# Rounding feed-forward weights on GpSimd alone, interleaved with their means, in a transformer layer on 8 cores

## The diff under test

GpSimd does the whole rounding: it clamps the piece to plus and minus the mean, multiplies by the inverse mean into an 8-bit integer tile `tint`, and copies this to fp8. The step `p2` on VectorE and ScalarE is gone; only the store of w_down is left as a delayed part. Means of the next weight alternate with rounding of the present one. Credits are given in 9 of 16 steps over all of attention, with the parts 8 steps behind the load, and the parts `p1` and `store` no longer wait for a step without division or residual.

```diff
-        bg = deque()
-        for m in range(2):
-            bg.extend(("mean", m, k) for k in range(32))
+        bg = deque(("mean", 0, k) for k in range(32))
         bg.append(("sum", 0, 0))
         bg.extend(("mod", 0, k) for k in range(24, 48))
-        bg.append(("sum", 1, 0))
         for m in range(2):
-            bg.extend(("tern", m, k) for k in range(32))
-        bg.extend(("mean", 2, k) for k in range(32))
-        bg.append(("sum", 2, 0))
+            for k in range(32):
+                bg.extend((("mean", m + 1, k), ("tern", m, k)))
+            bg.append(("sum", m + 1, 0))
         bg.extend(("tern", 2, k) for k in range(32))
...
-            if kind in ("mean", "p2"):
+            if kind in ("mean", "p1"):
                 held[...] = False
...
-                if when <= step and quiet and part(slot, *what):
+                if when <= step and (quiet or what[0] in ("p1", "store")) and part(slot, *what):
...
-                ps = {"mean": ["mean"], "tern": ["p1", "p2"], "mod": ["mod"],
+                ps = {"mean": ["mean"], "tern": ["p1", "store"][:1 + (m == 2)], "mod": ["mod"],
...
-                    later.append((step + bgs["ahead"] + 3 * i, (p, m, k), i == len(ps) - 1))
+                    later.append((step + bgs["ahead"] + i, (p, m, k),
+                                  i == (0 if kind == "tern" else len(ps) - 1)))
...
-            tick(slot, s, 9 if s % 16 in ((0, 2, 4, 7, 9, 11, 13) if s < 470 else ()) else None)
+            tick(slot, s, 8 if s % 16 in (0, 2, 4, 5, 7, 9, 11, 13, 15) else None)
...
 # ScalarE: the p2 part removed
-                    se.activation(dst, stg[b], AF.Identity, bias=cst[:, 2:3],
-                                  saturate=False).then_inc(stg_free[b], 1)
 # VectorE: the negated mean added, the p2 part removed
+                then(ve.tensor_scalar(ms[:, 3:4], ms[:, 0:1], -1.0, None, ALU.mult))
...
-                    ve.tensor_scalar(dst, stg[b], -RND, None, ALU.add,
-                                     saturate=False).then_inc(stg_free[b], 1)
 # GpSimd, p1
-                    ge.tensor_scalar(stg[b], stg[b], mstat[:, 4 * m + 1:4 * m + 2], RND,
-                                     ALU.mult, ALU.add).then_inc(own_g, 1)
+                    ge.tensor_scalar(stg[b], stg[b], mstat[:, 4 * m:4 * m + 1],
+                                     mstat[:, 4 * m + 3:4 * m + 4], ALU.min,
+                                     ALU.max).then_inc(own_g, 1)
...
-                    ge.tensor_scalar(stg[b], stg[b], RND + 1.0, RND - 1.0, ALU.min,
-                                     ALU.max).then_inc(p1_done, 1)
+                    ge.tensor_scalar(tint, stg[b], mstat[:, 4 * m + 1:4 * m + 2], 1.0, ALU.mult,
+                                     ALU.mult).then_inc(own_g, 1)
...
+                    dst = tdo[k % 2] if m == 2 else (tg, tu)[m][:, k * 1024:(k + 1) * 1024]
+                    ge.tensor_copy(dst, tint, saturate=False).then_inc(stg_free[b], 1)
...
```

More of the change, by code:

```diff
@@ L9 @@
 I32 = mybir.dt.int32
+I8 = mybir.dt.int8
 FP8 = mybir.dt.float8e4
@@ L49, in __init__ @@
         self.stg_uses = [0] * 4
-        self.p1i = {}
         self.make()
@@ L80, in make @@
                               "now": 0}
-        scaled, meaned = set(), set()
+        scaled, placed = set(), set()
         def put(kind, a, b, c, first=False):
@@ L136, in part @@
                     return False
-                self.p1i[(m, k)] = len(self.p1i)
-            if kind == "p2" and (m, k) not in self.p1i:
-                return False
-            if kind in ("mean", "p2"):
+            if kind == "store" and ("p1", m, k) not in placed:
+                return False
+            placed.add((kind, m, k))
+            if kind in ("mean", "p1"):
                 held[self.piece[("mean" if kind == "mean" else "tern", m, k)][0]] = False
@@ L390, in build_nc @@
     macc = at("macc", 206, [128, 96], F32)
+    tint = at("tint", 206.5, [128, 1024], I8)
     mstat = at("mstat", 2.34375, [128, 12], F32)
@@ L517, in build_nc @@
     own_g = sem("own_g")
-    fills, x_normp, q_done, p1_done, xo_done = (
-        sem("fills"), sem("x_normp"), sem("q_done"), sem("p1_done"), sem("xo_done"))
+    fills, x_normp, q_done, xo_done = sem("fills"), sem("x_normp"), sem("q_done"), sem("xo_done")
     cent, aff, siz = sem("cent"), sem("aff"), sem("siz")
@@ L1055, in take_out @@
                 dve.wait_ge(out[J.bank], J.use)
+                then(ve.tensor_scalar(ms[:, 3:4], ms[:, 0:1], -1.0, None, ALU.mult))
+                wait_own()
                 ve.reciprocal(ms[:, 1:2], ms[:, 0:1]).then_inc(scale_done, 1)
@@ L1371, in gpsimd_program @@
         pool, ge = View(nc.gpsimd), nc.gpsimd
-        rows = {"tern": 0, "own": 0, "q": 0}
+        freed = [None]
+        rows = {"own": 0, "q": 0}
         def load_wqk(c):
@@ L1392, in shift_rows @@
                     pool.wait_ge(km_done, c + 1)
-                    pool.wait_ge(p1_done, rows["tern"])
                     pool.wait_ge(q_done, rows["q"])
+                    if freed[0]:
+                        pool.wait_ge(stg_free[freed[0][0]], freed[0][1])
                     ge.tensor_scalar(qz[0][64:65, :], yrt[64:65, :], col[64:65, :], TOP,
@@ L1420, in background @@
                     pool.wait_ge(q_done, rows["q"])
-                    ge.tensor_scalar(stg[b], stg[b], mstat[:, 4 * m + 1:4 * m + 2], RND,
-                                     ALU.mult, ALU.add).then_inc(own_g, 1)
+                    ge.tensor_scalar(stg[b], stg[b], mstat[:, 4 * m:4 * m + 1],
+                                     mstat[:, 4 * m + 3:4 * m + 4], ALU.min,
+                                     ALU.max).then_inc(own_g, 1)
                     rows["own"] += 1
                     pool.wait_ge(own_g, rows["own"])
-                    ge.tensor_scalar(stg[b], stg[b], RND + 1.0, RND - 1.0, ALU.min,
-                                     ALU.max).then_inc(p1_done, 1)
-                    rows["tern"] += 1
+                    if freed[0]:
+                        pool.wait_ge(stg_free[freed[0][0]], freed[0][1])
+                    ge.tensor_scalar(tint, stg[b], mstat[:, 4 * m + 1:4 * m + 2], 1.0, ALU.mult,
+                                     ALU.mult).then_inc(own_g, 1)
+                    rows["own"] += 1
+                    if m == 2 and k >= 2:
+                        pool.wait_ge(d_td[k % 2], 16 * (k // 2))
+                    pool.wait_ge(pe_turn, 32)
+                    if m == 1:
+                        pool.wait_ge(mod_done, 48)
+                    pool.wait_ge(own_g, rows["own"])
+                    dst = tdo[k % 2] if m == 2 else (tg, tu)[m][:, k * 1024:(k + 1) * 1024]
+                    ge.tensor_copy(dst, tint, saturate=False).then_inc(stg_free[b], 1)
+                    freed[0] = (b, use)
         def between(slot):
@@ L1532, in background @@
             for kind, m, k in plan.parts[slot]:
-                if kind == "p2" and m == 2:
+                if kind == "store":
                     b, use = plan.piece[("tern", m, k)]
```

## The program it belongs to

```python
def _weight_quant(w):
    scale = 1.0 / jnp.clip(jnp.mean(jnp.abs(w)), 1e-05)
    wq = jnp.clip(jnp.round(w * scale), -1.0, 1.0) / scale
    ...
def _bitlinear(x, w):
    return jnp.einsum('bsi,oi->bso', _act_quant(x), _weight_quant(w))
...
h = _layernorm(x, axis=-1) * (1 + ca) + sa
x = x + ga * _L0_attn_ref(h, L0_attn_W_qkv)
h = _layernorm(x, axis=-1) * (1 + cb) + sb
gate = jax.nn.silu(_bitlinear(h, w_gate))
up = _bitlinear(h, w_up)
x = x + gb * _bitlinear(gate * up, w_down)
```

## Where the time went without the edit

| | |
|---|---|
| time, median of 3 | 1570.13 us (1569.14 to 1571.71) |
| profiled execution | 1573.53 us; span of its slowest core 1571.8 us |
| busy in the span: TensorE / VectorE / ScalarE / GpSimd | 1398.9 / 1111.8 / 1022.5 / 379.9 us |
| mean absolute value of a piece, VectorE | 96 x 1.21 us |
| fp8 write of a piece: VectorE / ScalarE | 64 x 0.69 / 32 x 1.13 us |
| DMA | 222.82 MB, mean 142 GB/s |

### Its profile

How to read it: one execution, slowest core, us unless ns; L and a number is a source line. 1 busy time by engine, 2 the same in 40 slices (tenths; PEclk the granted TensorE clock), 3 DMA queues, 4 the chain that set the end, 5 groups by cost and what they waited for, 6 DMA issues and landing times.

```text
span 1571.8 us, 29369 instructions; the slowest of 8 cores (1556.5 to 1571.8 us)
## 1 busy us (share of the span) xinstructions
PE 1398.9 (89%) x9702; PEld 955.1 (61%) x9702; DVE 1111.8 (71%) x1794; ACT 1022.5 (65%) x1322; POOL 379.9 (24%) x341
## 2 busy tenths in 40 slices
PE   0489899999999999999757996999999999999997
PEld 0354344434453354433346785888898888988886
DVE  5667787788766656678767776768686777777561
ACT  2348777787778877888925578756657474755451
POOL 7210000001256765541214452101010000101011
PEclk9689999999999999999979997999999999999998
DMA  8926655655254644456534544506042230405043
GB/s 275 294 65 198 201 162 183 212 208 204 97 165 155 174 161 148 148 163 221 186 111 128 169 144 149 168 2 188 2 121 69 65 125 27 163 2 162 2 146 110
DMA packets 88371, 222.82 MB, mean 142 GB/s; under 512 B 8480, under 2 KB 37408, under 8 KB 88224
## 3 DMA queue, kind: packets, MB, share of 16 engines
q1 hardware_dynamic: 86208, 214.60, 42.7%
q0 software_dynamic: 1728, 6.29, 2.3%
q10 hardware_dynamic: 288, 0.07, 0.0%
HBM read 206.24 MB, written 20.97 MB: 145 GB/s over the span
## 4 chain that ended last, share of the span: by engine, by line
PE 67%; DVE 13%; issue 6%; ACT 4%; DMA 4%; SPq 3%; POOL 3%; DVEq 0%; POOLq 0%; ACTq 0%
PE psS L710 13%; PE psS L719 13%; PE psV L740 12%; PE psV L636 10%; PE psS L620 9%; PE psP L583 3%; PE psP L599 3%; DVE Dt L1065 1%; DVE Dt L1071 1%; SPq L1496 1%; POOL stg L1421 1%; DMA stg<-wg 1%; SPq L1501 1%; DMA xin<-x 1%; ACT PT L929 1%
## 5 line engine op out<-in xcount | busy, mean ns | idle before, releaser
L929 ACT ACTIVATE PT<-psS 128x1024 bf16<-128x1024 f32 x512 | 508.1, 1027 | 145.5 <-PE psS L620 139.3
L620 PE MATMUL psS<-Qz,Kz 128*128 128x512 bf16 x1024 | 309.5, 385 | 28.6 <-ACT PT L929 21.3
L636 PE MATMUL psV<-PT,Vt 128*128 128x512 bf16 x1024 | 286.6, 382 | 16.4 <-DVE Rt L1075 16.2
L719 PE MATMUL psS<-hq,tu 128*128 128x256 bf16 x2048 | 249.0, 276 | 19.7 <-DVE gup L1268 19.7
L710 PE MATMUL psS<-hq,tg 128*128 128x256 bf16 x2048 | 248.5, 275 | 9.2 <-DVE hq L1169 9.2
L740 PE MATMUL psV<-gq,dt 128*128 128x256 bf16 x2048 | 235.2, 276 | 17.3 <-DMA dt<-td 12.4
L719 PEld LDWEIGHTS psS<-hq,tu 128*128 128x128 fp8e4 x2048 | 201.8, 99 | 46.7 <-issue 21.8
L740 PEld LDWEIGHTS psV<-gq,dt 128*128 128x128 fp8e4 x2048 | 202.5, 99 | 44.7 <-issue 19.4
L710 PEld LDWEIGHTS psS<-hq,tg 128*128 128x128 fp8e4 x2048 | 202.5, 99 | 35.2 <-issue 9.9
L620 PEld LDWEIGHTS psS<-Qz,Kz 128*128 128x128 bf16 x1024 | 92.3, 98 | 167.4 <-issue 96.8
L636 PEld LDWEIGHTS psV<-PT,Vt 128*128 128x128 bf16 x1024 | 99.4, 98 | 143.2 <-issue 28.8
(11 more groups left out here) (143 smaller groups left out, 1570.7 us busy)
## 6 DMA issues: line engine op xcount, KB each, us to landing
stg<-wg SPq DMA_DIRECT2D x64, 512.0 KB, 5.7
stg<-wu SPq DMA_DIRECT2D x64, 512.0 KB, 4.9
stg<-wd SPq DMA_DIRECT2D x64, 512.0 KB, 4.7
dt<-td SPq DMA_DIRECT2D x64, 512.0 KB, 4.6
wm<-wmodT SPq DMA_DIRECT2D x48, 512.0 KB, 9.2
xin<-x SPq DMA_DIRECT2D x16, 512.0 KB, 16.3
xr<-xT SPq DMA_DIRECT2D x32, 256.0 KB, 3.4
x2d<-xr SPq DMA_DIRECT2D x32, 256.0 KB, 2.0
```

The costliest lines, as they stand in the source:

```text
L620: ins = te.matmul(bankS(2 * b + hd), Kz[c % 2][hd][:, kt * 128:(kt + 1) * 128], Qz[g % 3][hd], start=True, stop=True)
L636: ins = te.matmul((psA, psD)[hd], Vt[c % 3][:, vo:vo + 128], PT[a % NPT][:, hd * 512:(hd + 1) * 512], start=(kt == 0), stop=(kt == 15))
L719: ins = te.matmul(bankS(2 + b)[:, o_ * 256:(o_ + 1) * 256], tu[:, w:w + 128], hq[g % 2][:, db * 256:(db + 1) * 256], start=(db == 0), stop ...
L929: se.activation(PT[s % NPT], psS[:, (s % 2) * 1024:(s % 2 + 1) * 1024], AF.Exp, scale=0.125).then_inc(act_exp, 1)
```

## Expected

The prediction took TensorE to bound attention and most of the feed-forward part; minus 34 us around the first down projection and 2 to 4 us more, with GpSimd's added work mostly hidden, gave 1534 us, range 1514 to 1556.

## Measured

Run time went up by 3.3%.

The changed kernel takes 1623.12 us (median, 1621.49 to 1703.82) against 1570.92 us for the kernel before in the same comparison: a ratio of 1.033, 95% interval 1.031 to 1.0351. It is slower by about 52 us, where 1534 us had been forecast.

The account below looks back on a forecast made before the run.

Parts of the forecast that it names:

- mostly hidden under TensorE: GpSimd's three rounding passes instead of two, about 3.3 us a piece, 96 times, were expected to cost little time.
- some 7 to 8 in 16: Starts per 16 attention steps that four buffers at 8 steps ahead would admit, although credits allowed 9.
- The rival that the prediction named: Query rows wait behind weight pieces, up to 32 times 3.3 us, and VectorE slows; half on TensorE's path: near 1585 us; slower 0.06.
- the rounding leaves the feed-forward part: All rounding was expected to end inside or just after attention, with 288 starts allowed for 219 items.
- The 34 us: Saving between the second and third gate/up groups, around the first down group: of 44.6 us about 10 stay.
- The 2 to 4 us: Estimated further saving: ScalarE loses its pieces beside the first two gate/up groups, VectorE the means at attention's end.
- The term of 44.6 us: Time between second and third gate/up groups beyond 28 us of matmuls, put down to late rounding, store, reload and unfinished quantization.
- the 10 us that the prediction let stand: Part of the 44.6 us around the first down group expected to stay, for five quantization stages still due.

## Looking back

### Why the prediction was wrong

The forecast was 1534 us, 36 us faster; the kernel became 3.3% slower, 1623 us. **The main cause is GpSimd's pace in steps 384 to 448 of the 512 attention steps.** There the planner places only pieces of w_down, up to 8 in 16 steps. Each takes GpSimd 3.69 us from piece to piece, so 8 of them with two query rows need 31 us in 16 steps, which lasted 20 us before. The rows that GpSimd adds to the next queries stand behind the pieces in its order, and TensorE waited 34.3 us for them. The stretch grew from 79.3 to 122.0 us, 42.7 of the 69.5 us by which attention became longer; the feed-forward part gave 19.9 back. With the same pieces spread to one in 4 steps it took 82.6 us, and the kernel as a whole went from 3.3% over the kernel before to 1.15%.

**The step that failed** is the one that called the added GpSimd work "mostly hidden under TensorE". It had both factors and did not multiply them where they meet. It put a piece at 3.3 us, which was close: 3.34 us of work, and 3.69 with the waits between the passes. It put the admitted pace at "some 7 to 8 in 16", which was right too: the trace has 6 to 8. But it judged the pieces by the room that GpSimd had in one stretch of the kernel before (94 of 150 us busy), where the list held some 5 roundings of two passes in 16 steps, and did not ask what the new order puts into its densest steps. As long as means and roundings alternate, 16 steps hold some 4 roundings, 15 us. When the means run out the same pace gives 8 roundings, 30 us, and GpSimd is the bound. The total was not what cost the time, its density in one stretch was: the same pieces at half that density took 39.4 of the 42.7 us off the stretch, and cost 6.2 us in the steps behind it.

**The rival that the prediction named** was right in its mechanism: query rows waiting behind weight pieces on GpSimd. With 6% it was given far too little. It put the kernel at 1585 us with 16 waits of 3.3 us; instead three waits in one stretch made up most of the loss, up to 14.1 us long, since the pieces that GpSimd had fallen behind with piled up ahead of each query row. The part of it that had VectorE slow beside GpSimd does not show in the means, the VectorE work that now runs beside the roundings: 1.216 us on average against 1.213 before. It exists all the same for other VectorE operations: with the old order and all roundings on GpSimd, row-norm operations with two inputs in on-chip memory took 1.31 us beside GpSimd's passes, beside the gate/up groups, and 0.68 us without them.

**The gain was there, but mis-sized and in another place.** That the rounding leaves the feed-forward part was right: the last piece is written at 799.7 us instead of 963.2. From the start of the first gate/up group (A0) to that of the third (A2) it saved 19.9 us on the slowest core and 14.4 us in the median of the cores, where 34 and some 2 to 4 were forecast. The 34 us were to come between the second gate/up group and the third, around the first down group; there it was 3 us (45.1 to 42.2 in the median). The 2 to 4 us were to come in the first two gate/up groups; there it was 12 us (142.3 to 130.6), and 17 on the slowest core. VectorE did its hundred instructions in the first of these groups in 50.2 us instead of 58.7, with GpSimd no longer at work beside it; how much of the gain that makes is not isolated.

The term of 44.6 us rested on a misread chain of waits: the second gate/up group was taken to end at 930.7 us, because the chain lists no later gate or up matmul of it. The chain lists only the work that released the next step, here ScalarE's. TensorE still ran that group, slowly, until 957.6 us. The up matmuls of the kernel before by windows (us, TensorE busy with the count of records, weight loads, clock, DMA share, GB/s), and TensorE's one wait for the reloaded weights, which would have shown it:

```profile
910.40:930.70 20.30, 9.74 (x82) 8.01 (x83) 1.00 0.49 140
930.70:957.70 27.00, 14.45 (x112) 11.17 (x110) 0.94 0.48 143
957.70:1003.20 45.50, 0.18 (x2) 0.00 (x0) 0.85 0.56 170
```

```profile
PE psV L740 <- DMA dt<-td: 12.4, 1, 12.4
```

So the idle gap before the first down matmul, at 970.3, was 12.4 us and not 44.6. After the change it is gone, but the first down group takes 42 us instead of 33, since quantized activations still come late: TensorE waits 7.7 us there for ScalarE's `gq`, in six pieces. That is near the 10 us that the prediction let stand. The core it was read on was also the one with the longest A0 to A2 in the trace before, 192.8 us where the others had 186 to 189.

**What was not forecast at all** is 29 us in steps 0 to 384 (12.3 and 16.6). The planner starts on average 7.6 loads in 16 steps there instead of 5.7, with the work 8 steps behind instead of 9. The DMA rate over 450 to 600 us rose from 159 to 217 GB/s, and modulation rows took 13.3 us instead of 9.2 to land (medians). With the first 128 steps at the pace of before, besides the last pieces at one in 4 steps, the kernel stood at 0.52% over the kernel before instead of 1.15%: about 10 us of the 29 hang on that pace. The rest, about 19 us, is only argued to come from the denser loads; no run isolates it.

**SyncE's queue** is a second limit behind the first. The store of a rounded piece waits in it behind the residual's store and its 4 to 5 us of landing, and the two buffers for rounded pieces (`tdo`) let GpSimd run only two pieces ahead. With the stores held back the stretch lost 39.7 instead of 42.7 us, with the clamp cut to 8 columns 29.9, with both 16.8. So in the kernel as it stands GpSimd's own work sets the tail, and a faster GpSimd alone would run into the store.

Of the change's parts, moving the rounding to GpSimd did no harm in attention by itself: with only that part made, and 5 pieces in 16 steps as before, attention took 685.3 us (median of the cores) against 688.1, and the kernel was 0.78% slower for another reason: A0 to A2 took 197.4 against 187.2 us, lost in the first gate/up group (92.7 against 79.0), where GpSimd's three passes and VectorE's work ran beside each other and VectorE's hundred instructions took 69.6 us instead of 58.7.

### What to carry to other kernels

Hold the work that is moved to an engine against that engine's room in each stretch of the new order, by the densest stretch and by the time from piece to piece, not by its sum against an average: up to 8 pieces of 3.69 us in 20 us stalled a kernel whose GpSimd was busy 29% of the span. When an engine that fills idle time also makes something small that the bound engine needs (here two query rows of 0.69 us), its backlog is paid there, so the fill must be paced below its rate, or the small thing put ahead of it (which no run here tried). A chain of waits names what released each step and leaves out what an engine still did meanwhile; before a gap in it is called idle, ask the windows of the engine itself.

### What the runs showed of the hardware

- Three dependent GpSimd passes of 1.18, 1.12 and 1.04 us came to 3.69 us from piece to piece: 0.23 us lay before the second pass, 0.13 us before the third and none before the next piece. With f32 in place, int8 from f32 and fp8 from int8 over 128 x 1024, the three lay within 15% of each other. The clamp on 8 instead of 1024 columns still took 0.34 us.
- VectorE wrote the same piece as fp8 from f32 in 0.69 us (median), GpSimd's cast from int8 took 1.04 us. The Trainium skill, "GPSIMD Engine Reference", section "Engine selection", puts GpSimd at about half of VectorE's speed for elementwise work with two inputs and at roughly line-rate for one input; here the cast, which has one input, took 1.5 times VectorE's pass. Since the input types differ, this case does not settle the second half of that.
- GpSimd's passes were longer beside the gate/up groups than in attention: with the rounding alone changed, on core 5, the clamp took 1.44 and the int8 pass 1.34 us on average there, where in the changed kernel's attention they took 1.19 and 1.13. VectorE's row-norm operations with two inputs in SBUF were longer there too: 1.31 us on average where GpSimd was busy for over half of their time, 0.68 us with no GpSimd pass beside them, while the operation that writes `sg` and reads one input from PSUM kept its 0.69 us.
- The granted clock fell with TensorE's stalls: 0.84 over the 122 us of steps 384 to 448 against 1.00 over the same steps before, so the stalled stretch, with waits of up to 14.1 us, ran some of its matmuls at the lower of the two levels, 1.2 GHz: TensorE was busy for 80.2 us instead of 73.5 with the same 330 matmuls.
